# Prefix attention stage: both score rounds in one slot, the selection behind the values, and one more slot of lag

## The edit

Four edits, all in the prefix stage. Both rounds of scores of a group are issued in the group's first slot, where before the first round stood in the third slot of the group before. In the second slot `pick` stands behind `values`, and on ScalarE `take_e` behind `silu_v`. `multiply_e`, `round_ve` and `split_ve` run one slot later (2, 3 and 3 slots behind the tile instead of 1, 2 and 2), with the split ahead of the multiplication in GpSimd's slot; `LAG` goes from 3 to 4. The value tiles have five buffers instead of four.

```diff
@@ -713,7 +713,7 @@
     KV = H * D
     HALF = H // 2
     COLS = 32
-    LAG = 3
+    LAG = 4
     EPS = 1e-5
     LEAST = -3.0e38
     assert G == BANK and KV == 2 * BANK and HALF * COLS == P and H == 2 * TILES
@@ -743,7 +743,7 @@
         eu_row = several("eu_row", 2, [P, G])
         e_tok = several("e_tok", 2, [P, TILES, H])
         r_tok = several("r_tok", 2, [P, TILES, H])
-        v_sb = several("v_sb", 4, [P, H, D])
+        v_sb = several("v_sb", LAG + 1, [P, H, D])
         ve_high, ve_low = several("ve_high", 2, [P, KV], F32R), several("ve_low", 2, [P, KV], F32R)
         parts = several("parts", 2, [P, H + 1, D])
         t2_sb = several("t2_sb", 2, [P, TILES, C])
@@ -877,16 +877,15 @@
                     wait(pe, "w_read", x)
                     add_tile(x, up_to, start=opens(x)).then_inc(S["w_made"], 1)
                 if tt == 0 and is_group(n):
+                    sums(n, 0)
                     sums(n, 1)
-                if tt == 2 and is_group(n + 1):
-                    sums(n + 1, 0)
                 if is_group(n + 1):
                     for h in (2 * tt, 2 * tt + 1):
                         keys(n + 1, h)
+                if is_tile(j):
+                    values(j)
                 if tt == 1 and is_group(n):
                     pick(n)
-                if is_tile(j):
-                    values(j)
                 if is_tile(x):
                     wait(pe, "w_read", x + 1)
                     add_tile(x, after).then_inc(S["w_closed"], 1)
@@ -920,13 +919,13 @@
 
             def silu_v(x):
                 wait(act, "v_made", x + 1)
-                wait(act, "ve_low_made", x - 3)
-                nc.scalar.activation(v_sb[x % 4][:].rearrange("p h d -> p (h d)"), v_ps[:], ACT.Silu).then_inc(S["v_taken"], 1)
+                wait(act, "ve_low_made", x - LAG)
+                nc.scalar.activation(v_sb[x % (LAG + 1)][:].rearrange("p h d -> p (h d)"), v_ps[:], ACT.Silu).then_inc(S["v_taken"], 1)
 
             def round_ve(x):
                 wait(act, "ve_made", x + 1)
                 wait(act, "w_closed", x - 1)
-                nc.scalar.copy(ve_high[x % 2][:], v_sb[x % 4][:].rearrange("p h d -> p (h d)")).then_inc(S["ve_high_made"], 1)
+                nc.scalar.copy(ve_high[x % 2][:], v_sb[x % (LAG + 1)][:].rearrange("p h d -> p (h d)")).then_inc(S["ve_high_made"], 1)
 
             def exponentials(m):
                 touch(ACT.Exp, 1)
@@ -944,17 +943,17 @@
                 n, tt = j // TILES, j % TILES
                 if tt == 3 and is_group(n + 2):
                     take_norm(n + 2)
-                if is_tile(j - 2):
-                    round_ve(j - 2)
+                if is_tile(j - 3):
+                    round_ve(j - 3)
                 if is_group(n + 1):
                     for h in (2 * tt, 2 * tt + 1):
                         silu_k(n + 1, h)
                 if tt == 0 and is_group(n):
                     exponentials(n)
+                if is_tile(j):
+                    silu_v(j)
                 if tt == 1 and is_group(n):
                     take_e(n)
-                if is_tile(j):
-                    silu_v(j)
                 if tt == 1 and is_group(n + 2):
                     normalise(n + 2)
                 elif j == SLOTS[0]:
@@ -977,12 +976,12 @@
                 m, tt = x // TILES, x % TILES
                 wait(pool, "v_taken", x + 1)
                 wait(pool, "e_taken", m + 1)
-                nc.gpsimd.tensor_tensor(v_sb[x % 4][:], v_sb[x % 4][:], e_tok[m % 2][:, tt, :].unsqueeze(2).to_broadcast([P, H, D]),
+                nc.gpsimd.tensor_tensor(v_sb[x % (LAG + 1)][:], v_sb[x % (LAG + 1)][:], e_tok[m % 2][:, tt, :].unsqueeze(2).to_broadcast([P, H, D]),
                                         ALU.mult).then_inc(S["ve_made"], 1)
 
             def split_ve(x):
                 wait(pool, "ve_high_made", x + 1)
-                nc.gpsimd.tensor_tensor(ve_low[x % 2][:], v_sb[x % 4][:].rearrange("p h d -> p (h d)"), plain(ve_high[x % 2][:]),
+                nc.gpsimd.tensor_tensor(ve_low[x % 2][:], v_sb[x % (LAG + 1)][:].rearrange("p h d -> p (h d)"), plain(ve_high[x % 2][:]),
                                         ALU.subtract).then_inc(S["ve_low_made"], 1)
 
             deviation(0)
@@ -990,10 +989,10 @@
                 n, tt = j // TILES, j % TILES
                 if tt == 1 and is_group(n + 2):
                     deviation(n + 2)
+                if is_tile(j - 3):
+                    split_ve(j - 3)
                 if is_tile(j - 2):
-                    split_ve(j - 2)
-                if is_tile(j - 1):
-                    multiply_e(j - 1)
+                    multiply_e(j - 2)
 
         @block.vector
         def _(dve):
```

## The computation

```python
kv = jnp.einsum('btd,ed->bte', x, W_kv).reshape(b, t, h, d, 2)
kv = jax.nn.silu(kv)
k, v = (kv[..., 0], kv[..., 1])
s = jnp.einsum('hd,bthd->bth', q_proj, k)
m_A = jax.lax.cummax(s, axis=1)
exp_scores = jnp.exp(s - m_A)
u_A = jnp.cumsum(exp_scores, axis=1)
w_A = jnp.cumsum(exp_scores[..., None] * v, axis=1)
output = w_A / u_A[..., None]
return output.mean(axis=2)
```

## The kernel as it stood

| what | value |
|---|---|
| median of 3 runs | 2724.9 us (2721.99 to 2726.5) |
| the profiled execution | 2724.65 us, span of the trace 2722.9 us |
| TensorE matmul busy, whole span | 2476.5 us, 91% |
| TensorE matmul busy, five windows of 100 us from 1,700 to 2,200 | 97.5 to 98.1 us each, granted clock 1.00 |
| VectorE, ScalarE, GpSimd busy in the same windows | 80 to 82, 77 to 79, 80 us of 100 |
| GpSimd `ve_low` (L985), mean of one | 2,409 ns, 128 of them |
| GpSimd `v_sb` times e (L980), mean of one | 1,901 ns, 128 of them |
| VectorE sum over heads (L1050), mean of one | 2,264 ns, 128 of them |

### Its profile

How to read it: one execution, slowest core, us unless ns; L and a number is a source line. 1 busy time by engine, 2 the same in 40 slices (tenths; PEclk the granted TensorE clock), 3 DMA queues, 4 the chain that set the end, 5 groups by cost and what they waited for, 6 DMA issues and landing times. The chain is left out here.

```text
span 2722.9 us, 33457 instructions
## 1 busy us (share of the span) xinstructions
PE 2476.5 (91%) x9686; PEld 1344.4 (49%) x9686; DVE 1821.8 (67%) x2347; ACT 1252.5 (46%) x1609; POOL 1532.5 (56%) x830
## 2 busy tenths in 40 slices
PE   8779999999999999999999679999999999556568
PEld 4424444444444444444443256666677676334448
DVE  7775666676666766667663348888888887686313
ACT  3213343434334343343434267777777777233220
POOL 0016666666666666666666447787787787422102
PEclk9969999999999999999999889999999999777795
DMA  5622222222222222222222111111111110410568
GB/s 166 188 61 60 70 77 81 62 67 77 77 81 61 67 77 77 80 61 67 76 63 64 52 33 36 36 29 34 36 35 35 35 36 23 136 39 24 203 238 250
DMA packets 190656, 209.02 MB, mean 77 GB/s; under 512 B 23576, under 2 KB 124448, under 8 KB 188832
## 3 DMA queue, kind: packets, MB, share of 16 engines
q1 hardware_dynamic: 166352, 187.11, 23.9%
q10 hardware_dynamic: 24208, 20.72, 2.4%
HBM read 167.53 MB, written 40.11 MB: 76 GB/s over the span
## 5 line engine op out<-in xcount | busy, mean ns | idle before, releaser
L492 PE MATMUL att<-probs,hv_tiles 128*128 128x512 f32 x2048 | 1019.5, 619 | 0.0
L579 ACT ACTIVATE probs<-scores 128x1024 f32<-128x1024 f32 x512 | 524.5, 1025 | 863.3 <-PE scores L487 863.3
L613 DVE TENSOR_REDUCE part_max<-side 128x1 f32<-128x1024 f32 x494 | 603.9, 1223 | 418.8 <-PE side L469 418.8
L605 POOL TENSOR_TENSOR sums<-sums,pair_sum 128x1024 f32<-128x1024 f32 x128 | 301.6, 2357 | 442.2 <-DVE pair_sum L631 442.2
L602 POOL TENSOR_TENSOR sums<-sums,probs 128x1024 f32<-128x1024 f32 x224 | 527.9, 2357 | 22.0 <-ACT probs L579 0.5
L492 PEld LDWEIGHTS att<-probs,hv_tiles 128*128 128x128 f32 x2048 | 347.4, 189 | 373.3 <-issue 372.4
L985 POOL TENSOR_TENSOR ve_low<-v_sb,ve_high 128x1024 fp32r<-128x1024 f32 x128 | 308.3, 2409 | 127.6 <-ACT ve_high L929 127.6
L1050 DVE TENSOR_REDUCE t_sb<-parts 128x128 f32<-128x1152 f32 x128 | 289.7, 2264 | 3.3
L487 PEld LDWEIGHTS scores<-g_cols,f_tiles 50*128 50x128 f32 x1024 | 95.6, 183 | 390.9 <-issue 367.0
L487 PE MATMUL scores<-g_cols,f_tiles 50*128 50x512 f32 x1024 | 258.4, 501 | 2.1 <-DVE part_max L613 1.4
L980 POOL TENSOR_TENSOR v_sb<-v_sb,e_tok 128x1024 f32<-128x1024 f32 x128 | 243.3, 1901 | 2.8 <-ACT e_tok L941 2.8
(11 more groups left out here) (164 smaller groups left out, 3192.4 us busy)
## 6 DMA issues: line engine op xcount, KB each, us to landing
hv_tiles<-hv_scratch SPq DMA_DIRECT2D x128, 256.0 KB
w_sb<-in_L_ffn_weight SPq DMA_DIRECT2D x32, 1024.0 KB, 8.3
f_tiles<-f_scratch SPq DMA_DIRECT2D x256, 100.0 KB
f_all<-f_scratch SPq DMA_DIRECT2D x32, 384.0 KB, 6.5
xin<-in_x SPq DMA_DIRECT2D x32, 256.0 KB, 3.2
hv_scratch<-hv ACTq DMA_DIRECT2D x32, 256.0 KB, 3.6
x_res<-in_x SPq DMA_DIRECT2D x16, 512.0 KB, 5.0
y_scratch<-y_out SPq DMA_DIRECT2D x16, 512.0 KB, 5.5
```

The lines of the kernel that those rows point to most:

```text
L492: done = nc.tensor.matmul(att[i][:, BANKS[h]], hv_tiles[slot][:, s * P:(s + 1) * P], probs[s][:, BANKS[h]], start=first, stop=final)
L579: nc.scalar.activation(probs[s][:], scores[:], ACT.Exp).then_inc(exped, 1)
L605: nc.gpsimd.tensor_tensor(sums[i][:], sums[i][:], pair_sum[:], ALU.add).then_inc(summed, 1)
L613: nc.vector.tensor_reduce(part_max[at // SET][:, at % SET, c:c + 1], source[:], AX.X, ALU.max).then_inc(side_free, 1)
```

## Forecast, written ahead of the run

The prediction took TensorE, 98% busy in the prefix stage, as the bound. Minus 11, minus 3 and plus 4 gave about 10 us less than 2724.9, shaded to 9: 2716 us, range 2703 to 2728.

## Measured

The kernel now needs 0.97% more time.

The changed kernel takes 2750.19 us (median of four, 2749.57 to 2752.61) against 2724.44 us for the kernel before in the same comparison: 1.0097 of its time, 95% interval 1.0079 to 1.0114, so 26 us slower. The forecast of 2716 us was on the wrong side, and outside its range.

The account below looks back on a forecast made before the run.

Parts of the forecast that it names:

- Step 1: Prefix stage, about 1,600 to 2,320 us: TensorE is busy 98%, so time moves only with what it issues or awaits.
- Step 2: Group's first slot: issuing both score rounds together saves TensorE an estimated 0.35 us a group, 32 groups: 11 us.
- Step 3: Second slot: TensorE's 0.50 us wait for the running sum becomes a wait for the previous tile's silu: 0 us.
- Step 4: Prefix stage: TensorE's 2.6 us of low-half waits go, minus 3 us; GpSimd's drain at stage end grows, plus 4 us.
- The strongest way to the other side: Fused rounds gain nothing, delay maximum, exponential, silu; values wait grows 0.4 us a group: about 2739 us; chance of slower 0.18.

## Looking back

### Why the prediction was wrong

**The main cause.** The change made the kernel 26 us slower (2724.44 to 2750.19 us) because both score rounds of a group now stand ahead of the keys in the group's first slot, in a kernel where GpSimd and ScalarE form a ring. With only the first round put back where it was, the kernel took 2729.7 us; with only the fused rounds in the kernel before, 2746.7 us. The ring is this: GpSimd splits tile x and then multiplies tile x+1 by e; ScalarE can round tile x+1 only after that; and GpSimd can split tile x+1 only after the rounding. One turn takes 5.41 us in the trace, and three of a group's four turns run at that pace. Taking a 1.2 us round out of TensorE's third slot can't make that slot shorter than a turn: it fell by 0.90 us, and the fourth slot, 4.75 us before, was drawn out to 5.41. In the first slot the keys came 0.74 us later to ScalarE, and behind them, in ScalarE's order, stand the exponential with its two table loads, the silu and the next rounding: that turn grew from 7.02 to 7.77 us. What shows the ring is the order of three calls on GpSimd. With the multiplication ahead of the deviation (small operations for the next norm, with late inputs) and of the split, a rounding runs beside a multiplication and the ring is open: the changed kernel then took 2710.7 us instead of 2750.2, and the fused rounds, 20.5 us slower than rounds apart with the ring closed, were 10.8 us faster than rounds apart (2710.7 against 2721.5 us). The deviation has to stand behind the multiplication as well: with the multiplication moved ahead of the split alone, the kernel took 2757.4 us, since the multiplication then queued behind the deviation, which stood 4.68 us for its inputs.

**Step 1, "TensorE is busy 98% of the time, so the time moves only with what it issues or waits for". This is the step that failed.** It held for the kernel before as it stood: opening the ring with the rounds apart left the group at 23.25 us, where it had been 23.27 us. But by the trace the ring was only 0.35 us behind, the idle time of ScalarE before a group's first keys in the long turn; a kernel can be at 98% on one engine and have a second limit right beneath. GpSimd at 80% and ScalarE at 78% didn't look like one, since neither is full; but round the ring there was next to no slack, and its turns of 5.43 us with 1.16 us of idle GpSimd time were in the trace before. The Trainium skill, in "Perfetto Trace Analysis", section "Identifying the Most-Contended Engine", names the engine with the highest occupancy as the one to work on first, and for TensorE judges the headroom by MFU (the share of the peak arithmetic) and by the busy share of the weight loads, not by that of the matmuls. In the trace before, between 1,620 and 2,290 us, the matmuls were busy 98% and the weight loads 70% (470.1 of 670 us). Here TensorE was given 0.35 us a group less to do and the kernel became 0.7 us a group slower, because what stood behind TensorE was a loop through two engines. The Trainium skill, in "Perfetto Trace Analysis", section "Optimization Strategy", says to find what blocks an engine in its gaps and to make that dependency start sooner; this trace agrees: 20.6 us of TensorE's gaps ended with the low halves, and with the multiplication, on which they depend, sooner in GpSimd's order the kernel took 2710.7 us.

**Step 2, fused rounds save 0.35 us a group on TensorE.** Right in size, wrong in what it is worth. Two rounds took 2.4 us apart and 2.05 us together. With the ring open the group was 0.34 us shorter with fused rounds (22.91 against 23.25 us), 11 us in 32 groups, against 10.8 us measured and 11 us forecast. With the ring closed, the rounds fused made the group 0.7 us longer instead. That the prediction had this term at minus 11 us without a condition is the same fault as in step 1. The Trainium skill, in "TensorEngine Tiling (Array Packing)", section "Key Properties", says that a change of tiling mode drains the engine; the trace agrees in that the entry and the exit of a round are paid once instead of twice.

**Step 3, the selection behind the values is worth nothing.** Right in the wait itself: one of 0.50 us for the running sum became one of 0.44 us for the silu, and that slot is 6.34 us before and 6.33 after. The wait for the silu stayed at 14.7 us in the kernel that was 40 us faster by GpSimd's order, so it isn't the cause either. The prediction saw that the fused rounds delay keys, table loads and silu alike, but stopped there: behind the silu in ScalarE's order stands the next rounding, and that is where the delay cost.

**Step 4, one slot more of lag takes away the waits for the low halves, minus 3 us, and adds 4 us of drain.** The first half is wrong, from the code as much as from the trace: the split moved a slot later together with its reader, so the distance between them stayed one slot, and the slack went to the multiplication, which hadn't been waiting. So the later order alone changed nothing here: with the score round put back, TensorE's waits for the low halves to 2,320 us were 2.4 us, against 2.6 us before. With the fused rounds they grew, to 20.6 us. The drain has the right sign, but its size isn't shown: with the score round put back the kernel was 5.7 us slower than before at an unchanged pace, and in its trace the time from the last values to the last sum was 4.7 us longer, but began 3.6 us earlier, so the stage ended only 1.1 us later. With GpSimd's order changed too and the rounds apart, that time was 18.5 us instead of 23.9, and the kernel with the same lag took 2721.5 us, no more than before.

**The strongest way to the other side** named 2739 us through a longer silu wait. It had both score rounds push the exponential and the silu later, which is what happened, and the direction right. But the wait in TensorE's second slot didn't grow, 0.44 us against 0.50. The delay went on to the next rounding and came back to TensorE from the third slot on as the wait for the low halves, 0.5 us of it ahead of each next first slot.

Not settled: the last few us. The fused rounds alone cost 22.7 us and the rest of the change alone 5.7, which is 28.4 us in sum, where the whole change cost 25.8. The difference is within the intervals of these runs, and neither it nor the 5.7 us was traced to a cause.

### What to carry to other kernels

Before work is moved off the busiest engine's slot, look whether two other engines hand a buffer to and fro within a slot: add up one turn (here split 2.40, multiplication 1.90 and rounding 1.05 us, with the handovers 5.41 us) and compare it with the slot that would be left. A constant small idle time on an engine that isn't full (here 1.16 us in turn after turn, always ended by the same partner) was the mark of the ring in this trace, and another order of the calls, in which one engine works on another tile meanwhile, opened it. When an in-order engine gets a new order, look as well at what stands first in each slot: a small operation with late inputs, as the deviation here with its 4.68 us of standing, can hold up large ones whose inputs are ready.

### What the runs showed of the hardware

Between 1,620 and 2,290 us TensorE's granted clock was 1.00 in the kernel before and in the changed one. In the kernel with the multiplication ahead of the split, but behind the deviation, it was 0.99 with the rounds fused and 0.97 with the rounds apart. The rows here are from the last. Its timeline, at the end of a wait of 1.38 us for the low halves, and its windows around that point (the last three columns are granted clock, DMA share and GB/s):

```profile
2077.10 0.79 PE L818 MATMUL w_ps<-ve_high,up_to 128*128 128x512 f32 x1 [1.38 <-POOL ve_low L985]
```

```profile
2066.00:2078.00 12.00, 10.19 (x45) 7.84 (x45) 9.78 (x15) 10.91 (x18) 7.91 (x8) 0.95 0.12 33
2078.00:2092.00 14.00, 14.00 (x65) 8.89 (x65) 8.82 (x7) 6.98 (x9) 10.31 (x6) 0.92 0.10 27
2092.00:2116.00 24.00, 22.20 (x108) 15.99 (x106) 18.08 (x21) 17.89 (x27) 17.72 (x13) 1.00 0.09 27
```

The clock fell from its upper level, 2.4 GHz, to the lower, 1.2 GHz, for a part of these windows, after TensorE had stood idle for that wait, and came back during full work; the first matmul took 0.79 us instead of 0.50. That group was 26.15 us long instead of 24.7, and 11 of 26 groups were as long within 0.2 us; with the rounds fused, where the wait is 1.26 us, 5 of 26 were 1.5 us longer than the rest. Each of these long groups shows a granted clock of 0.93 or 0.94, and each of the others 1.00. The same wait in the group before (1.37 us) passed without it, so a wait of this size is no sure cause; but here the kernels whose waits grew lost more than the waits.
